# A software-pipelined window-attention block on one core: separate instruction orders for even and odd steps, and the second final product in another PSUM bank

## What was changed

The common `step` of each engine is replaced by four lists: `first_step`, `second_step`, `even_step` and `odd_step`. The epilogue's lists are reordered too. What differs on PE: all of fc2, and the projection as well, now stands behind the first window pair's transposed scores, where it stood ahead of them; q is computed before k; the second pair's transposed scores come before the turn to the a stage. On DVE the maxima of window pair 0 come first, where those of pairs 1 and 3 did. On ACT `c_silu(c, 0)` now precedes `d_out` in odd steps, and in even steps PE puts attention pair 3 between the two fc1 products. The second final product of an image is written to p_scoreT and no longer to p_d, so it no longer waits for the first one's eviction; the next step's first transposed scores wait for its own eviction. The v product of the very first half also goes to p_scoreT, where it was p_a[0]; the late biases move from p_d to p_c[1], and the table load at the end of the first step is Exp and no longer Silu. The late weights and the fourth half of x are issued in the prologue. No arithmetic of the result changes.

The diff, cut to its core (the lists of `step` that are taken out stand in the kernel above; those of GpSimd and most of the epilogue are left out):

```diff
+        def v_bank(h):
+
+            return p_a[0] if h.follows(1) else p_scoreT
...
-                    sp.wait_ge(fin_kept[half], loop.image(c))
+                    sp.wait_ge(fin_kept[half], loop.image(c + half))
                     sp.dma_start(dst, out_sb[:, half, :]).then_inc(out_dma[half], 16)

...
             def prologue(loop):
                 load_x(loop.half(2))
+                load_late()
+                load_x(loop.half(3))
...
 
             def step_odd(loop, more, d):
+                if more and d:
+                    load_x(loop.half(3))
                 if more:
-                    load_x(loop.half(3))
                     spread_q(loop.half(2))
                     spread_v(loop.half(2))
...
             def a_v(h):
                 pe.wait_ge(xn_full, h.n())
-                if h.second():
-                    pe.wait_ge(v_kept, h.n(1))
-                else:
+                if not h.second():
                     pe.wait_ge(q_high, h.n())
                     pe.wait_ge(q_low, h.n())
                 for p in range(PAIRS):
-                    last = pe.matmul(p_a[0][:, C * p:C * p + C], xn[:, C * p:C * p + C], wv_cols[:],
+                    last = pe.matmul(v_bank(h)[:, C * p:C * p + C], xn[:, C * p:C * p + C], wv_cols[:],
                                      start=True, stop=True)
                 last.then_inc(v_ready, 1)
 
@@ -708,14 +734,14 @@
                 pe.wait_ge(q_high, h.n())
                 pe.wait_ge(kd_high[0], h.n())
                 pe.wait_ge(kd_high[1], h.n())
-                pe.wait_ge(v_kept, h.n())
                 pe.wait_ge(k_low, h.n())
                 if not h.follows(1):
+                    pe.wait_ge(q_low, h.n())
                     pe.wait_ge(bias_kept, 1)
-                elif with_a:
-                    pe.wait_ge(xn_tok_set, h.n(-1))
-                if h.second():
-                    pe.wait_ge(ob_kept, 1)
+                else:
+                    pe.wait_ge(v_kept, h.n())
+                    if with_a:
+                        pe.wait_ge(xn_tok_set, h.n(-1))
                 for win, columns in ((1, 2 * KEYS), (0, KEYS)):
                     for p in range(PAIRS):
                         for j in range(QUADS):
@@ -738,6 +764,10 @@
                     pe.wait_ge(kd_low[1], h.n())
                     if h.follows(1):
                         pe.wait_ge(probs_ready[PAIRS - 1], h.n(1))
+                    else:
+                        pe.wait_ge(v_kept, h.n())
+                    if h.c == 0 and h.follows(2):
+                        pe.wait_ge(fin_kept[1], h.loop.image(-1))
                 else:
                     pe.wait_ge(probs_ready[p - 1], h.n())
                 dst = p_scoreT[:].rearrange("row (win j q) -> row win j q", win=2, j=QUADS)
@@ -807,6 +837,8 @@
...
+                    else:
+                        pe.wait_ge(ob_kept, 1)
                 three_passes(c_banks(h)[t][:, h.cols], [weights(F1_ + t)], [(yn_h[:, h.cols], yn_l[:, h.cols])]
                              ).then_inc(fc1_ready[t], 1)
 
...
-                    pe.wait_ge(fin_kept[1], loop.image(c - 1))
+                    pe.wait_ge(fin_kept[0], loop.image(c - 1))
                 for n in tiles:
                     tile = kv_tok[:, n // 4, n % 4]
...
-            def d_final(loop, c, half):
+            def d_final(loop, c, half, dst):
                 if half == 0:
                     pe.wait_ge(m_high, loop.image(c))
                     pe.wait_ge(m_low, loop.image(c))
                     pe.wait_ge(d_kept, loop.image(c))
                     pe.wait_ge(y2_low, loop.halves(c))
-                elif half == 1:
+                elif dst is p_scoreT:
+                    pe.wait_ge(probs_ready[PAIRS - 1], loop.half(1).n())
+                else:
                     pe.wait_ge(fin_kept[0], loop.image(c))
-                three_passes(p_d[:], [(m_h[:], m_l[:])], [(y2_h[:, half], y2_l[:, half])]
+                three_passes(dst[:], [(m_h[:], m_l[:])], [(y2_h[:, half], y2_l[:, half])]
                              ).then_inc(fin_ready[half], 1)
 
...
+            def first_step(loop):
+                b, a, next_a, c, tail = loop.half(0), loop.half(1), loop.half(2), loop.half(-1), loop.half(-2)
+                b_score(b, True)
+                a_q(a)
                 b_scoreT(b, 0)
-                scores_read(b)
-                if with_a and with_c:
-                    a_back(a)
-                if with_c:
-                    c_yT(c)
-                if with_tail:
-                    c_kv(tail)
-                if with_next:
-                    a_transpose(next_a)
+                a_k(a)
                 b_scoreT(b, 1)
                 b_attn(b, 0)
-                if with_d:
-                    d_kvT(loop, -1)
-                if with_a and with_c:
-                    a_k(a)
-                    a_q(a)
+                load_weights()
                 b_scoreT(b, 2)
-                if with_d:
-                    d_bT(loop, -1)
+                scores_read(b)
+                a_transpose(next_a)
+                a_v(a)
                 b_attn(b, 1)
-                if not with_c:
-                    load_weights()
-                if with_c:
-                    c_back(c)
                 b_scoreT(b, 3)
-                if with_d:
-                    d_mT(loop, -1)
                 b_attn(b, 2)
-                if with_a:
-                    a_v(a)
-                if with_d:
-                    d_final(loop, -1, 0)
-                if with_c:
-                    c_fc1(c, 0)
-                if with_d:
-                    d_final(loop, -1, 1)
-                if with_c:
-                    c_fc1(c, 1)
                 b_attn(b, 3)
-                if not with_c:
-                    load_biases()
-                if with_d:
-                    pe.wait_ge(fin_kept[1], loop.image(-1))
+                load_biases()
+
+            def second_step(loop):
+                b, a, next_a, c, tail = loop.half(1), loop.half(2), loop.half(3), loop.half(0), loop.half(-1)
+                b_score(b, True)
+                c_transpose(c)
+                b_scoreT(b, 0)
+                c_project(c)
+                b_scoreT(b, 1)
+                c_yT(c)
+                scores_read(b)
+                a_back(a)
+                b_attn(b, 0)
+                a_transpose(next_a)
+                b_scoreT(b, 2)
+                a_q(a)
+                a_k(a)
+                b_scoreT(b, 3)
+                c_back(c)
+                b_attn(b, 1)
+                a_v(a)
+                b_attn(b, 2)
+                c_fc1(c, 0)
+                c_fc1(c, 1)
+                b_attn(b, 3)
+
+            def even_step(loop, more):
+                b, a, next_a, c, tail = loop.half(0), loop.half(1), loop.half(2), loop.half(-1), loop.half(-2)
+                b_score(b, True)
+                c_transpose(c)
+                b_scoreT(b, 0)
+                c_fc2(tail)
+                c_project(c)
+                b_scoreT(b, 1)
+                scores_read(b)
+                a_back(a)
+                c_yT(c)
+                if more:
+                    a_transpose(next_a)
+                c_kv(tail)
+                b_attn(b, 0)
+                b_scoreT(b, 2)
+                a_q(a)
+                a_k(a)
+                b_attn(b, 1)
+                c_back(c)
+                b_scoreT(b, 3)
+                b_attn(b, 2)
+                a_v(a)
+                c_fc1(c, 0)
+                b_attn(b, 3)
+                c_fc1(c, 1)
+
+            def odd_step(loop):
+                b, a, next_a, c, tail = loop.half(1), loop.half(2), loop.half(3), loop.half(0), loop.half(-1)
+                b_score(b, True)
+                c_transpose(c)
+                b_scoreT(b, 0)
+                c_project(c)
+                c_fc2(tail)
+                b_scoreT(b, 1)
+                c_yT(c)
+                scores_read(b)
+                a_back(a)
+                c_kv(tail)
+                b_attn(b, 0)
+                a_transpose(next_a)
+                b_scoreT(b, 2)
+                d_kvT(loop, -1)
+                a_q(a)
+                a_k(a)
+                b_scoreT(b, 3)
+                d_bT(loop, -1)
+                c_back(c)
+                b_attn(b, 1)
+                d_mT(loop, -1)
+                a_v(a)
+                b_attn(b, 2)
+                c_fc1(c, 0)
+                d_final(loop, -1, 0, p_d)
+                c_fc1(c, 1)
+                d_final(loop, -1, 1, p_scoreT)
+                b_attn(b, 3)
+                pe.wait_ge(fin_kept[0], loop.image(-1))
 
...
                 b_score(b, False)
                 c_transpose(c)
-                c_fc2(tail)
                 b_scoreT(b, 0)
                 c_project(c)
-                scores_read(b)
+                c_fc2(tail)
+                b_scoreT(b, 1)
                 c_yT(c)
-                b_scoreT(b, 1)
                 b_attn(b, 0)
                 b_scoreT(b, 2)
```

(229 more changed lines are left out.)

210 lines of the change are left out of this document (110 added, 100 removed).

## The program it belongs to

```python
# block 0: attention in 8x8 windows (8 heads of 16), then an MLP
win = windows(x)                                   # (8*16, 64 tokens, 128)
q, k, v = split(layernorm(win) @ in_w.T + in_b)
attn = softmax(q @ k.T / sqrt(16))                 # per window and head
win = win + (attn @ v) @ out_w.T + out_b
y = unwindow(win)
y = y + silu(layernorm(y) @ fc1_w.T + fc1_b) @ fc2_w.T + fc2_b
# block 1: linear attention over the 1024 pixels of an image
q, k, v = wq @ y + bq, wk @ y + bk, wv @ y + bv    # 64 channels
out = wo @ (q.T @ k / 1024 @ v.T) + bo + y         # done as (M + I) @ y + d
```

## Where the time went without the edit

| | |
|---|---|
| median of three runs | 371.51 us (369.45 to 372.06) |
| the profiled execution: its time, its span | 368.75 us, 367.0 us |
| mean granted TensorE clock | 0.956 of full speed |
| PE busy | 325.3 us (89%) |
| PEld busy (weight loads, beside PE) | 275.4 us (75%) |
| DVE busy | 278.4 us (76%) |
| ACT busy | 243.9 us (66%) |
| POOL busy | 165.0 us (45%) |

### One profiled run, no edit

How to read it: one execution, slowest core, us unless ns; L and a number is a source line. 1 busy time by engine, 2 the same in 40 slices (tenths; PEclk the granted TensorE clock), 3 DMA queues, 4 the chain that set the end, 5 groups by cost and what they waited for, 6 DMA issues and landing times. The chain is left out here.

```text
span 367.0 us, 9985 instructions
## 1 busy us (share of the span) xinstructions
PE 325.3 (89%) x3424; PEld 275.4 (75%) x3424; DVE 278.4 (76%) x850; ACT 243.9 (66%) x449; POOL 165.0 (45%) x177
## 2 busy tenths in 40 slices
PE   6958798989899899989898999989898999977875
PEld 6847686869787887869686887869686977856563
DVE  5565588968699887978799687978799878694652
ACT  5447476866869586757869386757869496853360
POOL 5504264645527262636437162636437352622420
PEclk9999699989999999989999899989999999998995
DMA  5230203030322123130403123130403122210011
GB/s 132 65 94 17 65 23 96 18 103 0 82 92 60 55 57 114 29 86 4 139 29 76 39 56 115 27 87 4 139 29 73 41 67 79 50 38 2 0 60 57
DMA packets 31859, 21.99 MB, mean 60 GB/s; under 512 B 22432, under 2 KB 23776, under 8 KB 31840
## 3 DMA queue, kind: packets, MB, share of 16 engines
q1 hardware_dynamic: 31744, 21.62, 21.7%
q10 hardware_dynamic: 96, 0.13, 0.2%
HBM read 4.95 MB, written 4.19 MB: 25 GB/s over the span
## 5 line engine op out<-in xcount | busy, mean ns | idle before, releaser
L1123 ACT ACTIVATE probs<-p_scoreT 128x512 f32<-128x512 f32 x64 | 38.1, 595 | 57.2 <-PE p_scoreT L751 55.2
L519 POOL TENSOR_SCALAR rstd<-mv 128x4 f32<-128x4 f32 (+1 forms) x33 | 7.5, 227 | 129.0 <-DVE mv L1307 128.7
L1366 DVE TENSOR_REDUCE row_max<-p_x 128x8 f32<-128x512 f32 x64 | 42.5, 684 | 10.9 <-PE p_x L723 10.9
L766 PE MATMUL p_attn<-vd,probs 128*64 128x34 f32 x1024 | 47.2, 246 | 0.0
L537 POOL TENSOR_TENSOR hid_l<-hid,hid_h 128x512 fp32r<-128x512 f32 x30 | 37.8, 1275 | 16.9 <-ACT hid_h L1158 8.4
L766 PEld LDWEIGHTS p_attn<-vd,probs 128*64 128x64 f32 x1024 | 37.7, 140 | 9.4 <-issue 5.5
L747 PE MATMUL p_scoreT<-qd_h,kd_h 128*128 128x256 f32 x128 | 39.6, 309 | 0.1
L529 POOL TENSOR_SCALAR kd_l<-k_l,head_a 128x512 fp32r<-128x512 f32 x15 | 23.9, 1595 | 33.7 <-issue 33.7
L521 POOL TENSOR_TENSOR rstd<-rstd,minus_half 128x4 f32<-128x4 f32 (+1 forms) x33 | 37.0, 1122 | 2.8
L747 PE MATMUL p_scoreT<-qd_l,kd_h 128*128 128x256 f32 x128 | 36.6, 286 | 0.0
L747 PE MATMUL p_scoreT<-qd_h,kd_l 128*128 128x256 f32 x128 | 36.4, 285 | 0.0
(11 more groups left out here) (239 smaller groups left out, 920.0 us busy)
## 6 DMA issues: line engine op xcount, KB each, us to landing
qd_l<-q_l SPq DMA_DIRECT2D x64, 64.0 KB, 2.0
vd<-v_tok SPq DMA_DIRECT2D x64, 64.0 KB, 2.2
qd_h<-q_h SPq DMA_DIRECT2D x62, 64.0 KB, 2.0
out<-out_sb SPq DMA_DIRECT2D x15, 256.0 KB, 2.2
x_in<-in_x SPq DMA_DIRECT2D x14, 256.0 KB, 2.9
x_first<-in_x SPq DMA_DIRECT2D x2, 256.0 KB, 3.0
fc_rows<-in_L_conv_fc_w SPq DMA_DIRECT2D x2, 128.0 KB, 2.8
out<-out_sb SPq DMA_DIRECT2D x2, 128.0 KB, 2.1
```

Source lines behind the costliest of these rows:

```text
L766: last = pe.matmul(p_attn[64 * win:64 * win + 64, 2 * VB * j:2 * VB * (j + 1)], probs[:, p % 2, win, j, :], vd[:, h.par, 2 * p + win, :, : ...
L1123: act.activation(probs[:, p % 2], p_scoreT[:].rearrange("row (win j q) -> row win j q", win=2, j=QUADS), ACT.Exp, scale=SCORE_SCALE).then_ ...
L1366: dve.tensor_reduce(row_max[:, p].rearrange("row (j a) -> row j a", a=2), score(p).rearrange("row j (a k) -> row j a k", a=2), AXIS_X, ALU.max
```

## On the chip

Faster: a run takes 6.7% less time than it did.

The changed kernel takes 345.42 us (median of four, 344.06 to 347.45) where the kernel before takes 370.48 us (median of four). The ratio is 0.9329, with a 95% interval of 0.9252 to 0.9405. The profiled execution took 347.45 us.

A forecast was written before the change was run, and what follows sets the result against it. PE was taken to set the pace, busy for 325.3 of 367.0 us. Gains of 21 us in all, against 6 us of new waits, gave 371.5 - 21 + 6 = 356.5 us, with a range of 347 to 368 us.

The forecast's parts named there:

- The moved scores cover fc2's wait, 11 us, and the second final product loses its own, 1.8 us: Behind the transposes of o, moved work fills fc2's hid_l wait, 11 us off; second final product's eviction wait, 1.8 us, goes.
- New waits cost 6 us: Tighter ACT and DVE lists, first transposed scores waiting for the second final product's eviction, second silu behind another: 6 us added.
- Fewer long waits give back 4 us of clock: Middle and start: lower clock costs some 7 to 10 us over the whole span, of which 4 us counted as won.
- The start gives 3 us: Around the first two steps: the o_h wait and half the waits ahead of the scores go, 3 us less.
- The epilogue gives 1 us: Epilogue, idle for 12.4 of 47 us: the wait for yn_tok (1.9 us) may give 1 us.
- The strongest way to the other side: the scores reach PE before their maximum: New head: scores precede maximum or freed bank, adding about 0.5 us in 15 steps, 379 us; slower by over 1%: 0.08.

## Looking back

### Why the prediction was right in direction and too small

The main cause of the gain is that PE no longer stands still, at the head of its list, for the low part of the hidden layer (hid_l), which fc2 needs. In an odd step of before, it was idle for 1.52 us between the transposes of the attention output and fc2. Now the first pair's transposed scores and the projection are there. With fc2 and the projection put back ahead of them the kernel took 373.6 us instead of 345.4, and the wait was back at 1.9 us in each odd step. Some 9 of those 28 us are another wait that the edit itself made (pair 1's scores for pair 0's exponential), which leaves about 19 us, an estimate, that hang on the position within the new orders. The position alone is not enough: it also needs the matching orders on the other engines and the other bank, as the runs below show, and what the parts are worth does not add up.

What failed in the prediction is the size of three terms of its sum: the clock (4 us counted, about 6 measured in the middle alone), the start (3 us counted, 4.9 measured) and the epilogue (1 us counted, 2.6 in the traces and 3.1 by the run with the old lists).

**"The moved scores cover fc2's wait, 11 us, and the second final product loses its own, 1.8 us": right.** Of 14.1 us of waiting for hid_l, 0.8 us remain, and the wait for out_sb is gone.

**"New waits cost 6 us": right in size, but only half of it is waits.** The forecast for the twelve steps of the middle, without the clock, was 11 + 1.8 - 6 = 6.8 us less. Measured are 13.8 us less, of which about 6 us are clock: the four slow odd steps had 21.4 to 21.6 us of busy time where their like at full clock had 20.0. That leaves 7.8 us. The waits for hid_l and out_sb shrank by 13.0 us in these steps, but PE's idle time only by 10.5 (16.4 to 5.9 us), so some 2.5 us of other waiting came in on balance, mainly 0.38 us ahead of the projection in each odd step. The rest of the price is busy time: the clock apart, the same products have 2.7 us more of it. No wait for the eviction of the second final product shows ahead of the transposed scores, though the forecast had counted on one. An even step had 0.34 us of idle time before and has none now, with 17.25 us busy in 17.25 us.

**"Fewer long waits give back 4 us of clock": right in kind, too small.** The middle alone gave about 6 us. That the idle time is the cause was tested: with 20 unread bf16 products (1.28 us) in the wait of the kernel before, and fc2 starting no sooner, all six odd steps ran at 1.00, where four ran at 0.93, the twelve steps of the middle took 240.3 instead of 246.0 us, and the kernel 363.9 instead of 367.5 us. I had read the middle's mean clock of 0.97 as one figure and taken half of the loss as won. Cut by steps, the loss sits in four odd steps alone, behind the one wait that the change takes away, so all of it was to be counted.

**"The start gives 3 us": too small.** The waits named for it, 1.5 us for o_h and half of the 5.1 us ahead of the scores, already come to 4.1 us. The two profiled executions differ by 4.9 us up to the third step, of which 2.3 us lie ahead of the first scores. There PE was idle for 0.84 us before, for the eviction of the first v, which is in another bank now; I had not counted that. The wait stands in all six traces with the old start and in none of the four with the new one. The other 1.5 us of the 2.3 are not shown to be the change's: the first scores began at 17.4 to 19.3 us in those six and at 16.8 to 17.9 us in the four. The first two steps can give more than the 2.5 us seen here. With the same new start, the first step took 18.3 and 18.4 us in two traces, at a mean clock of 0.81, and 13.9 and 14.3 us in the two others, at 1.00, where the kernel before has 18.4 us at 1.00. The third step so began at 52.1 and 52.4, or at 49.2 and 49.6 us, against 57.0 us before. Why the clock differs there stays open.

**"The epilogue gives 1 us": too small, and this was the step argued least.** Its stretch, which begins with the last odd step, went from 46.6 to 44.0 us. With the old epilogue's lists it was back at 46.3 us, and the kernel took 348.5 us, 3.1 us more. I had credited one wait, for yn_tok. Several waits went (yn_tok 1.9, m_l 0.8, and hid_l 1.5 us, which the forecast had under fc2's wait), against one new wait of 2.8 us for y.

Together the terms were 10.8 + 3 + 1 = 14.8 us; the two traces show 13.8 + 4.9 + 2.7 = 21.4 us, and the medians 25.1 us. The remaining 3.7 us are between executions: the profiled one was the fastest of four before and the slowest of four after. I have no trace of a faster one to say where they lie; the mean clock was higher (0.979 and 0.984 against 0.973) in the two at 344.1 us. The first step is a candidate: at the full clock it is some 4 us shorter, and the kernel's mean clock would then be about 0.983, an estimate from the 18.27 us at 0.81.

**"The strongest way to the other side: the scores reach PE before their maximum": real, and averted by the other engines' lists.** With PE's transposed scores alone moved ahead, in the kernel before, the time was 389.5 us instead of 367.5, with 22.3 us of waiting for the maximum, because DVE took pair 0 third.

How much each order brings was not foreseen by the sum of single waits. With one common list and the old banks, moving pair 0 on PE and DVE gave nothing (ratio 0.9991). In its fastest execution, the one with a trace, the long wait and the lower clock were both gone from the middle, and yet the twelve steps took 243.9 us, only 2.1 us less: the rest came back as short waits (four in an odd step) and as more busy time for the same products. Pair 1 woven in as well brought the kernel to 1.2% below the one before, and pair 2 with q ahead of k to 2.0%, or 8.6 of the middle's 13.8 us, of which about 6 us are clock. My theory that pair 0 alone would give over half of the gain fell. The last 5.2 us of the middle were not split further; separate lists and the other bank are the candidates, and the bank's own wait there is 1.8 us.

The other bank is not a small matter within the new orders. With the second final product back in the first one's bank the kernel took 359.2 us, and the twelve steps of the middle 246.2 us, as long as before: all of the middle's gain was gone. Silu now stands ahead of the eviction, and in each odd step PE waited 0.69 us for the first eviction and some 1.1 us for the second. In the old order, with the eviction first, the shared bank had cost 0.3 us.

The clock's two levels and the cost of each fall are in the rows. In a slow odd step of before, whose mean clock is 0.93, products of 512 columns follow each other every 0.42 us behind the 1.52 us wait (1.2 GHz) and every 0.23 us later in the step (2.4 GHz):

```profile
161.05 0.63 PE L620 MATMUL p_c<-hid_h,wh 128*128 128x512 f32 x1
161.47 0.63 PE L620 MATMUL p_c<-hid_l,wh 128*128 128x512 f32 x1
...
177.12 0.40 PE L620 MATMUL p_c<-yn_l,wh 128*128 128x512 f32 x1
177.35 0.40 PE L620 MATMUL p_c<-yn_h,wl 128*128 128x512 f32 x1
```

The price was 1.5 us of PE time per fall. The Trainium skill tells in "TensorE: Matmul & The Clock Gate", section "HAM oscillation — how this bites in real kernels", of a loop whose wait for data throttles the array again in every turn, so that the transition is paid each time instead of once. The trace agrees in part: the wait recurs in six odd steps, and four of them paid, 1.5 us each.

The even step's 17.25 us busy in 17.25 us is no proof that it can't be shorter, for the busy time of the same odd step was 19.98, 20.81, 20.09 and 20.44 us in four orders at the full clock. The Trainium skill says in "Trainium Kernel Development and Optimization", section "Performance Expectations", that matmul busy time is a bad metric of the distance to the roof, since matmuls are pipelined, and that the share of the weight loads is a good one. The trace agrees as far as it goes: PEld is busy for 14.5 of those 17.25 us, and in those four orders its busy time varied by 0.5 us, from 16.84 to 17.31, where PE's varied by 0.8.

### What to carry to other kernels

Cut the trace by step before summing: a mean clock or a total of waits over a loop hides which step pays. Here the stretch at the lower clock belonged to the wait ahead of it and went with it. When work is moved into a gap on the busiest engine, follow its inputs on the others in the same breath; moved alone it cost 22 us here, moved with one input's order it gave nothing, and only with all the front of the step woven did it pay. A PSUM bank freed of a shared eviction is worth what the order of the evicting engine makes it: 0.3 us a step in one order, 1.8 us in the other. So take out the parts of a change one by one before calling any of them small: without the moved position, and without the other bank, the middle of this kernel gained nothing.

### What the runs showed of the hardware

One idle stretch of 1.52 us in a step with 2.2 us of idle time in all was enough, in four steps of six, for the granted clock to fall (mean 0.93 over the step). In the other two it did not fall, though the stretch was the same (1.52 and 1.54 us) and their idle time much the same (2.2 and 2.0 us). Nor did a longer wait make it fall more often: with 1.9 us in each odd step and 2.8 us of idle time in all, in the kernel with fc2 and the projection put back, three of six odd steps had the lower clock. Twenty 128x128 bf16 products that nobody reads, 1.28 us long, kept the clock up in all six steps.
